# ScalarE makes xn of the second norm, GpSimd gates the context base planes, and the x planes come in halves of knots

**Profiler page.** The page is one execution under the profiler, slowest core; times in us unless marked ns, Lnnn a source line. Parts: engine busy times, 40 slices in busy tenths (PEclk is TensorE's granted clock), DMA queues, the critical chain, the costliest instruction groups (busy, mean ns, idle before and its releaser), DMA issues.

```text
span 114.1 us, 2517 instructions; the slowest of 8 cores (110.6 to 114.1 us)
## 1 busy us (share of the span) xinstructions
PE 100.8 (88%) x883; PEld 78.4 (69%) x883; DVE 78.0 (68%) x251; ACT 67.4 (59%) x169; POOL 43.2 (38%) x58
## 2 busy tenths in 40 slices
PE   5999999999993798749999999789999899896891
PEld 2355767677892798649999987457777655664680
DVE  1907878938686149898690448498797687899721
ACT  5018996676864679419600003977698998992210
POOL 7140989999999999990000000000000000000000
PEclk9999999999999589985999999999999999999999
DMA  3899999999930000000000000000000000000001
GB/s 79 163 246 294 300 338 311 328 315 323 330 128 0 0 6 0 0 0 0 0 6 0 0 0 0 0 0 6 0 9 0 0 3 0 6 0 0 0 0 46
DMA packets 3180, 9.23 MB, mean 81 GB/s; under 512 B 352, under 2 KB 1632, under 8 KB 3168
## 3 DMA queue, kind: packets, MB, share of 16 engines
q1 hardware_dynamic: 3168, 9.08, 26.3%
HBM read 8.94 MB, written 0.13 MB: 80 GB/s over the span
## 4 chain that ended last, share of the span: by engine, by line
PE 62%; DVE 19%; ACT 12%; issue 4%; ACTq 0%; DVEq 0%
PE bank L938 11%; PE bank L334 9%; PE bank L943 7%; PE bank L183 7%; PE bank L452 7%; PE bank L420 6%; DVE norm_xn L230 4%; PE bank L363 3%; PE bank L987 3%; ACT exps L323 2%; PE bank L375 2%; ACT ctx_kan_u L504 2%; DVE ctx_kan_planes L548 1%; ACT ctx_kan_u L498 1%; ACT probs L344 1%
## 5 line engine op out<-in xcount | busy, mean ns | idle before, releaser
L732 POOL TENSOR_TENSOR spl<-spl,scaler 128x384 f32<-128x384 f32 x24 | 23.4, 1008 | 3.3 <-DMA spl<-in_spline 3.3
L334 PE MATMUL bank<-consts,exps 128*128 128x128 f32 x112 | 16.3, 278 | 1.1 <-ACT exps L323 0.8
L323 ACT ACTIVATE exps<-bank,cross_row_max 128x256 f32<-128x256 f32 x32 | 13.4, 482 | 5.1 <-DVE cross_row_max L463 5.0
L334 PEld LDWEIGHTS bank<-consts,exps 128*128 128x128 f32 x112 | 12.4, 141 | 4.6 <-ACT exps L323 3.2
L463 DVE CUSTOM_DVE_ANT_0 bank<-bank,mask_q 128x256 f32<-128x256 f32 x32 | 12.6, 455 | 3.1 <-PE bank L452 3.1
L348 DVE COPY probs<-bank 128x512 f32<-128x512 f32 x15 | 10.3, 688 | 5.8 <-PE bank L334 4.9
L323 ACT ACTIVATE exps<-bank,self_row_max 128x128 f32<-128x128 f32 (+1 forms) x32 | 11.2, 453 | 1.9 <-DVE self_row_max L430 1.9
L938 PE MATMUL bank<-ctx_kan_planes,spl 128*128 128x128 f32 x64 | 9.5, 296 | 0.4 <-issue 0.4
L183 PE MATMUL bank<-idle_in 128*128 128x512 bf16 x26 | 8.7, 498 | 1.2 <-DVE idle_in L1142 1.2
L344 ACT ACTIVATE probs<-bank 128x512 f32<-128x512 f32 x13 | 7.8, 599 | 2.7 <-PE bank L334 2.5
L938 PEld LDWEIGHTS bank<-ctx_kan_planes,spl 128*128 128x128 f32 x64 | 8.6, 209 | 0.7 <-issue 0.7
(11 more groups left out here) (135 smaller groups left out, 203.7 us busy)
## 6 DMA issues: line engine op xcount, KB each, us to landing
spl<-in_spline SPq DMA_DIRECT2D x6, 768.0 KB, 12.4
out_w<-in_out_w SPq DMA_DIRECT2D x1, 640.0 KB, 20.6
scaler<-in_scaler SPq DMA_DIRECT2D x3, 192.0 KB, 9.0
base<-in_base SPq DMA_DIRECT2D x1, 576.0 KB, 14.1
rope_c<-in_rope SPq DMA_DIRECT2D x1, 576.0 KB, 19.3
ffn_i<-in_ffn SPq DMA_DIRECT2D x1, 576.0 KB, 21.3
uniform<-in_uniform SPq DMA_DIRECT2D x1, 256.0 KB, 8.2
mask_q<-in_mask_q SPq DMA_DIRECT2D x1, 256.0 KB, 19.7
```

Of the source, the lines that this page charges most:

```text
L323: last = nc.scalar.activation(exps[u % len(exps)][:, g * w:(g + 1) * w], bank[:, g * w:(g + 1) * w], ACT.Exp, bias=self.row_max[t][:, h:h ...
L334: last = nc.tensor.transpose(banks[self.turn_bank[u]][:, b * P:(b + 1) * P], exps[u % len(exps)][:, b * P:(b + 1) * P], ident)
L732: nc.gpsimd.tensor_tensor(dst, kan_w(r, c), scaler[:, r], ALU.mult).then_inc(done, 1)
```

**Starting point.**

- time, median of 3: 115.4 us (115.3 to 116.66)
- profiled execution: time 115.89 us, span of its slowest core 114.1 us
- spans of the cores: 110.6 to 114.1 us
- PE busy: 100.8 us, 88% of the span
- DVE busy: 78.0 us, 68%
- ACT busy: 67.4 us, 59%
- POOL busy: 43.2 us, 38%, none of it past half of the span

**Reference program.**

```python
def reference(x, ctx, mask, ...):
    x = x + self_attention(layernorm(x), ...)            # 16 heads of 8, causal
    x = x + cross(layernorm(x), ctx, ctx, mask, ...)     # q, k, v = layernorm(x), ctx, ctx
    x = x + ffn(layernorm(x), ...)
    return x

def kan_linear(x, base_w, spline_w, spline_scaler):
    base = silu(x2) @ base_w.T
    bases = b_splines(x2, grid)                          # 8 cubic bases per feature
    spline = bases.reshape(n, -1) @ (spline_w * spline_scaler[..., None]).reshape(out, -1).T
    return base + spline

def cross(q, k, v, attn_mask, ...):
    qkv = kan_linear(concatenate((q, k, v), axis=2), qkv_base_w, qkv_spline_w, qkv_scaler)
    queries, keys, values = split_heads(qkv)
    scores = rope(queries) @ rope(keys).T / sqrt(8) + attn_mask
    return kan_linear(softmax(scores) @ values, out_base_w, out_spline_w, out_scaler)
```

**Modification.** Five things are changed together.

- xn of the second norm was the tenth VectorE step; now VectorE makes a one-column shift (minus mean times the inverse root) and ScalarE makes xn as Identity with this bias and the scale.
- The silu planes of the context are gated on GpSimd, in two operations each: (tanh + 1) * 0.5, then times ctx. The 0.5 had been in the weights, whose scaling by 0.5 is dropped for the context.
- The norm steps of tile 1 stand between the masks of the context's tile 1 and the first pieces of the x planes of tile 0.
- The x planes are made in two halves of two knots each. The two squares of a half share a bank, so VectorE's first cube waits for both squares.
- TensorE's order of products is changed: the transpose of xn of tile 0 stands behind the turn of the attention output of tile 1, that of tile 1 behind all context products.

```diff
--- before.py
+++ after.py
@@ -165,7 +165,7 @@
         small_w = sem("small_w")
         ctx_scaled = sem("ctx_scaled")
         ctx_v_scaled = sem("ctx_v_scaled")
-        base_summed = sem("base_summed")
+        gate_halved = sem("gate_halved")
         kan_w_ready = [sem(f"kan_w_ready{n}") for n in range(2)]
         out_w_ready = sem("out_w_ready")
         ffn_ready = sem("ffn_ready")
@@ -192,7 +192,7 @@
 
             def __init__(self, name, bank_of):
                 self.bank_of = bank_of
-                self.v = [sb(f"{name}_v{t}", [P, 15]) for t in range(NT)]
+                self.v = [sb(f"{name}_v{t}", [P, 16]) for t in range(NT)]
                 self.xn = [sb(f"{name}_xn{t}", [P, D]) for t in range(NT)]
                 self.xt = sb(f"{name}_xt", [P, NT, P])
                 self.step = [sem(f"{name}_step{t}") for t in range(NT)]
@@ -229,6 +229,18 @@
                 elif n == 9:
                     nc.vector.tensor_scalar(self.xn[t][:], x[:, t], mean, r2, ALU.subtract, ALU.mult).then_inc(self.normed.sem, 1)
 
+            def dve_shift(self, dve, t):
+
+                v = self.v[t]
+                dve.wait_ge(self.step[t], 9)
+                nc.vector.tensor_scalar(v[:, 15:16], v[:, 6:7], v[:, 14:15], -1.0, ALU.mult, ALU.mult).then_inc(self.step[t], 1)
+
+            def act_normed(self, act, t):
+
+                v = self.v[t]
+                act.wait_ge(self.step[t], 10)
+                nc.scalar.activation(self.xn[t][:], x[:, t], ACT.Identity, bias=v[:, 15:16], scale=v[:, 14:15]).then_inc(self.normed.sem, 1)
+
             def dve(self, dve, tiles):
 
                 for n in range(10):
@@ -482,6 +494,7 @@
                 self.tanh_out = event(name + "_tanh_out")
                 self.silu = event(name + "_silu")
                 self.masked = event(name + "_masked", NB)
+                self.shared_bank = name == "x_kan"
                 self.order = [k + n for k in range(NB // 2) for n in (0, NB // 2)] + [NB]
 
             def at(self, i):
@@ -523,7 +536,7 @@
             def dve_cubes(self, dve, t, i):
                 far, near = self.far[t][:, self.at(i)], self.near[t][:, self.at(i)]
                 far2, near2 = self.squares(t, i)
-                await_(dve, self.squared, t, 2 * i + 1)
+                await_(dve, self.squared, t, 2 * i + (2 if self.shared_bank else 1))
                 nc.vector.scalar_tensor_tensor(out=far, in0=far2, scalar=1.0 / 6.0, in1=far, op0=ALU.mult, op1=ALU.mult).then_inc(self.cubed.sem, 1)
                 await_(dve, self.squared, t, 2 * i + 2)
                 nc.vector.scalar_tensor_tensor(out=near2, in0=near2, scalar=4.0 / 6.0, in1=near, op0=ALU.mult, op1=ALU.mult).then_inc(self.cubed.sem, 1)
@@ -619,11 +632,15 @@
         def in_banks_of(*pairs):
             return lambda t, i: tuple(bank[:].rearrange("p (k q) -> p k q", k=4) for bank in pairs[t])
 
+        def in_halves_of(*pairs):
+
+            return lambda t, i: tuple(pairs[t][i][:, n * 2 * P:(n + 1) * 2 * P].rearrange("p (k q) -> p k q", k=2) for n in range(2))
+
         def in_planes(planes):
             return lambda t, i: (planes[t][:, 2 * i:2 * i + 2], planes[t][:, 4 + 2 * i:6 + 2 * i])
 
         ctx_kan = Splines("ctx_kan", lambda t: ctx_t[:, t * P:(t + 1) * P], lambda t: (ld["ctx"], 16), 1, in_banks_of((banks[6], banks[7]), (banks[4], banks[7])))
-        x_kan = Splines("x_kan", lambda t: norm2.xt[:, t], lambda t: (norm2.out.sem, t + 1), 1, in_banks_of((banks[1], banks[5]), (banks[4], banks[7])),
+        x_kan = Splines("x_kan", lambda t: norm2.xt[:, t], lambda t: (norm2.out.sem, t + 1), 2, in_halves_of((banks[1], banks[5]), (banks[4], banks[7])),
                         temps=(ctx_kan.u, ctx_kan.far, ctx_kan.near))
         out_kan = WholeSplines("out_kan", lambda t: cross.o_feat[:, t], lambda t: (cross.flipped_out.sem, t + 1), 2, in_planes(x_kan.planes),
                           temps=(ctx_kan.u, ctx_kan.far, ctx_kan.near), planes=ctx_kan.planes)
@@ -747,10 +764,19 @@
                             sum_ctx(4 * part + n - 1, planes[n - 1])
                     sum_ctx(4 * part + 3, planes[3])
                 pool.wait_ge(ld["base"], 16)
-                nc.gpsimd.tensor_tensor(base[:, 1], base[:, 1], base[:, 2], ALU.add).then_inc(base_summed, 1)
-                pool.wait_ge(base_summed, 1)
-                nc.gpsimd.tensor_scalar(kan_w(1, NB), base[:, 1], 0.5, None, ALU.mult).then_inc(kan_w_ready[1], 1)
-                for c in PLANE_ORDER:
+                nc.gpsimd.tensor_tensor(base[:, 1], base[:, 1], base[:, 2], ALU.add).then_inc(kan_w_ready[1], 1)
+
+                def gate_ctx(t):
+                    await_(pool, ctx_kan.tanh_out, t)
+                    plane = ctx_kan.planes[t][:, NB]
+                    nc.gpsimd.tensor_scalar(plane, plane, 1.0, 0.5, ALU.add, ALU.mult).then_inc(gate_halved, 1)
+                    pool.wait_ge(gate_halved, t + 1)
+                    nc.gpsimd.tensor_tensor(plane, plane, ctx_t[:, t * P:(t + 1) * P], ALU.mult).then_inc(ctx_kan.silu.sem, 1)
+
+                gate_ctx(0)
+                for n, c in enumerate(PLANE_ORDER):
+                    if n == 4:
+                        gate_ctx(1)
                     scale(0, c, kan_w(0, c), kan_w_ready[0])
                 nc.gpsimd.tensor_scalar(kan_w(0, NB), base[:, 0], 0.5, None, ALU.mult).then_inc(kan_w_ready[0], 1)
                 pool.wait_ge(ld["out"], 16)
@@ -831,24 +857,28 @@
                 self_att.act_copy(act, 10)
                 self_att.act_copy(act, 11)
                 ctx_kan.act_fold(act, 1, 0)
-                norm2.act(act, 0)
+                norm2.act_normed(act, 0)
                 ctx_kan.act_distance(act, 1, 0)
                 self_att.act_values(act, 1)
                 ctx_kan.act_clip(act, 1, 0)
                 self_att.act_flip_out(act, 1)
                 ctx_kan.act_square(act, 1, 0)
+                norm2.act(act, 0)
                 ctx_kan.act_tanh(act, 1)
-                x_kan.act_fold(act, 0, 0)
-                x_kan.act_distance(act, 0, 0)
-                x_kan.act_clip(act, 0, 0)
-                x_kan.act_square(act, 0, 0)
+                for i in range(2):
+                    x_kan.act_fold(act, 0, i)
+                    x_kan.act_distance(act, 0, i)
+                    x_kan.act_clip(act, 0, i)
+                    x_kan.act_square(act, 0, i)
                 x_kan.act_tanh(act, 0)
+                norm2.act_normed(act, 1)
                 norm2.act(act, 1)
-                x_kan.act_fold(act, 1, 0)
-                x_kan.act_distance(act, 1, 0)
-                x_kan.act_clip(act, 1, 0)
                 act.wait_ge(ctx_kan.masked.sem, 2 * NB)
-                x_kan.act_square(act, 1, 0)
+                for i in range(2):
+                    x_kan.act_fold(act, 1, i)
+                    x_kan.act_distance(act, 1, i)
+                    x_kan.act_clip(act, 1, i)
+                    x_kan.act_square(act, 1, i)
                 x_kan.act_tanh(act, 1)
                 for t in range(NT):
                     cross_keys_out(t)
@@ -1044,18 +1074,18 @@
                 ctx_products(0, range(4, 5), v=False)
                 self_att.pe_values(pe, 1, 2)
                 self_att.pe_values(pe, 1, 3)
+                ctx_products(0, range(5, 7), v=False)
+                self_att.pe_turn_out(pe, 1)
                 norm2.pe(pe, 0)
-                ctx_products(0, range(5, 6), v=False)
-                self_att.pe_turn_out(pe, 1)
-                ctx_products(0, range(6, 8), v=False)
+                ctx_products(0, range(7, 8), v=False)
                 self_att.pe_flip(pe, 1)
-                ctx_products(0, range(8, 9), v=False)
-                ctx_products(0, range(0, 2), qk=False)
+                ctx_products(0, range(0, 4), qk=False)
                 project_out(1)
-                ctx_products(0, range(2, 9), qk=False)
+                ctx_products(0, range(4, 8), qk=False)
+                ctx_products(0, range(8, 9))
                 ctx_products(1, range(0, 9), v=False)
+                ctx_products(1, range(0, 9), qk=False)
                 norm2.pe(pe, 1)
-                ctx_products(1, range(0, 9), qk=False)
                 x_products(0, range(0, 9), v=False)
                 x_products(1, range(0, 7), v=False)
                 rotate(0)
@@ -1168,20 +1198,36 @@
                 self_att.dve_max(dve, 11)
                 residual(0, self_proj, proj_bank[0], x2_added)
                 self_att.dve_copy(dve, 9)
-                norm2.dve(dve, [0])
-                ctx_kan.dve_silu(dve, 0)
+                for n in range(9):
+                    norm2.dve_step(dve, 0, n)
+                norm2.dve_shift(dve, 0)
                 self_att.dve_divide(dve, 1)
                 ctx_kan.dve_cubes(dve, 1, 0)
                 ctx_kan.dve_spline(dve, 1, 0)
                 ctx_kan.dve_masks(dve, 1, 0, (0, 1))
                 residual(1, self_proj, proj_bank[1], x2_added)
-                ctx_kan.dve_masks(dve, 1, 0, (2, 3))
```

(28 more changed lines are left out.)

**Estimate beforehand.** No engine is full; TensorE stands still for one chain: self attention, residual, layer norm of each tile, spline planes. Gains of 1.6 and 2.1 us take 110.6 to about 107; 107 + 1.3 + 1.0 = 109.3 us, range 107.4 to 112.2.

**Outcome.** New time over old: 0.961, so faster.

The changed kernel takes 111.16 us (median of 4 executions, 111.13 to 111.34) against 115.74 us for the kernel before on the same chip (4 executions): a ratio of 0.961, 95% interval 0.955 to 0.967. The profiled execution took 111.13 us with a span of 109.3 us, so the time stands 1.8 us over the span; for the kernel before it is also 1.8 (115.89 and 114.1).

The account below looks back on a forecast made before the run.

Parts of the forecast that it names:

- the direction: Whole kernel: the change makes it faster, chance 0.92; within 2% 0.06, slower 0.02.
- the first step: Tile 0's xn on ScalarE behind the first folds: o_lane copy and what hangs on it about 1.6 us earlier.
- a core at full clock was to reach 107 us: Whole kernel, core without clock loss: from 110.6 to about 107 us.
- norm_xt of tile 1 was to come 1.6 us earlier: Second norm, tile 1: norm_xt at 47.2 instead of 48.8 us, about 1.6 us earlier.
- The halves were to give 2.1 us: x planes of tile 1 in halves: TensorE's 28 products end near 54.8 instead of 58.5, 2.1 us more gain.
- the 3.5 us between the slowest core and one at full clock: Slowest core, 114.1 us at clock 0.970: 3.5 us lost to 1.2 GHz stretches behind idle TensorE.
- An allowance of 1.0 us for clock lost: TensorE's clock: most cores keep 2.4 GHz, part of the loss stays on one of eight; 1.0 us added.
- The offset from span to time: Whole kernel: the time stands 1.3 us over the span.
- The gates on GpSimd: Context silu planes: two gates of about 0.9 us each replace a 1.2 us scaling, ending before their planes are used.

**Why the prediction was right on the time and wrong on the way.**

**Main cause.** The time fell from 115.7 to 111.2 us (ratio 0.961, interval 0.955 to 0.967) because TensorE no longer stands behind VectorE operations that wait for GpSimd. In the kernel before, xn of the second norm (the normalized x, made by VectorE with its operands in SBUF) took 1.6 to 2.9 us for tile 0 and, on five of eight cores, 2.0 to 2.2 us for tile 1, ending each time when GpSimd's run of operations paused; masks of the same size with one operand in PSUM took 0.22 us each in the midst of such a run, and ScalarE made xn in 0.48 to 0.49 us.

From the last value products of the self attention to the end of the first 28 query and key products of x tile 1, a core at full clock needed 25.3 us before (32.98 to 58.28) and 23.35 us after (33.59 to 56.94): 1.95 us. Half of it, 0.95 us, lies ahead of norm_xt of tile 1 (the turned xn), and 1.0 us behind it, where the halves act. The slowest core had needed 28.4 us for the same stretch (33.29 to 61.71), 3.1 us more than the core at full clock. Together that is 5.1 us, and the span of the slowest core fell by 4.8 us (114.1 to 109.3). The 3.1 us are a cascade that had hit most cores: TensorE's waits for tile 0 let its clock fall, the core came to xn and the silu of tile 1 about 1.3 us later, there it met GpSimd's run of 3.3 us, waited, and on the slowest core the clock fell a second time. After the change all clocks are 0.999 to 1.000 and all spans 108.5 to 109.3 us. VectorE still meets GpSimd's run, with the silu plane of x tile 0 (1.39 us instead of 0.28 on the slowest core), but at a point where TensorE has other products to do.

What each part is worth by itself is known only in part. Taken out of the changed kernel, xn on ScalarE costs nothing, the gates on GpSimd 0.9 to 1.4 us, the halves 2.1 to 2.7 us (by the ratio and by the time). The new order alone was not run, nor the halves alone, so their shares in the kernel before are not shown.

The Trainium skill, "SBUF — State Buffer", section "Who interferes with whom", says that VectorE and GpSimd share a pair of SBUF ports as an exclusive lock, taken by whoever issues first for a whole instruction, and that VectorE contends there when both its inputs are in SBUF or a tensor_scalar runs in a two-port mode. The trace agrees on who waits: xn is a tensor_scalar, the silu has two inputs in SBUF, the masks one in PSUM. It differs in length: with idle matmuls added to the kernel before, xn took 3.36 us on one core, through all of a run of eight GpSimd instructions of 0.42 us each, not through one.

**Right: the direction, and most of the first step.** The prediction placed o_lane of tile 1 (ScalarE's copy of the last self attention products) about 1.6 us earlier. Measured from the same value products it came 1.7 us earlier (37.02 to 35.91 on the clocks of two cores that stand 0.6 us apart).

**Wrong: the credit for it.** The prediction gave it to moving xn to ScalarE. With xn of both tiles put back on VectorE in the changed kernel the time stays at 111.23 us. The order and the gates on GpSimd do it as well: ScalarE's copy of norm_xt no longer stands ahead of o_lane, and tile 1's xn starts 0.9 to 2.2 us ahead of GpSimd's run. With xn moved alone in the kernel before, six cores had spans of 109.0 to 109.2 us, but the time was 115.2 us, since on the other two the clock fell for tile 0 and the silu of tile 1 then waited for GpSimd (1.83 and 2.18 us).

**Wrong: a core at full clock was to reach 107 us; it reached 108.5 to 109.3.** Two terms were mis-sized: together they were to give 3.7 us of path and gave 1.95.
- norm_xt of tile 1 was to come 1.6 us earlier, at 47.2 us. Measured from the same value products it came 0.95 us earlier. xn was ready at about 46.5, but TensorE turns it only behind all value products of the context, at 47.6, and norm_xt was written at 47.9 to 48.2. The engine's own order was read as if nothing stood ahead of the turn. With the turn moved ahead of five of the nine value products of tile 1, norm_xt comes 2.0 us earlier than before the change and the kernel takes 109.94 us, 1.2 us less.
- The halves were to give 2.1 us. They give 1.05 us of path: the 28 products end 9.3 us behind the turn of xn instead of 10.4. From start to start, ScalarE's distance and clip steps over 128x256 take 0.40 to 0.54 us where 128x512 takes 0.61 to 0.75, so two halves take 5.4 us instead of 4.4, and TensorE still waits 0.78 and 0.62 us. The prediction took the fixed costs of the extra instructions as contained in its 2.1 us, and that was the error.

**Wrong, and opposite: clock and offset.** The prediction put the 3.5 us between the slowest core and one at full clock down to TensorE's lower clock; part of it was the wait for GpSimd in xn of tile 1. An allowance of 1.0 us for clock lost on one of eight cores was not needed; it was 0. The offset from span to time was taken as 1.3 us, from a median beside the span of another execution; in one and the same execution it is 1.8 us before and after. These two make 0.5 us less than was added, against a span 2.3 us longer than forecast: 107 + 1.3 + 1.0 was 109.3, measured is 109.3 + 1.8 = 111.1, 1.9 above, inside the range of 107.4 to 112.2. That the time fell inside it owes something to luck: with the credit misplaced and both gains of the path too large, the width of the range, 4.8 us, kept it there.

**What the halves do besides.** With whole x planes in the changed kernel TensorE waits 2.71 us ahead of tile 1, the clock falls to half on six of eight cores (28 products in 4.74 to 5.02 instead of 3.39 us), and the time is 113.9 us. The prediction counted them as path alone. The wait comes from the new order, which turns xn behind all value products: with whole planes in the old order TensorE waited 0.64 us there.

**What the clock did not do.** With idle matmuls in all three waits of the kernel before, the clock held through tile 0 on all cores, and the time stayed at 115.9 us: on three cores xn of tile 1 took 3.3 us, waiting for GpSimd. So the clock is one link of the cascade and not its cause.

**The gates on GpSimd.** In the changed kernel they end at least 2.2 us before TensorE uses their planes, so that part of the prediction was right. With them back on VectorE the kernel took 112.6 us in two executions, 1.4 us more than the changed one, of which 0.92 us is TensorE's wait for the silu plane of tile 1. How often the silu meets GpSimd's run there stays open: in two more executions one core had a span of 116.1 and 116.6 us, and no trace of these exists. A placement of the silu at another point of VectorE's order was not tried.

**What to carry to other kernels.**

When a small VectorE operation takes several times what its shape costs elsewhere, lay GpSimd's timeline beside it: if it ends where a GpSimd run pauses, change the order or the engine of either one, and look at every core, since the slowest of eight sets the time and the others may show the same operation at 0.45 us. Before counting an earlier input as a gain, read what stands ahead of its consumer in the consumer's own queue; here 1.1 us lay there. Splitting a chain in halves pays the fixed part of every instruction twice, but it can be worth more than its path if it breaks a wait that would let TensorE's clock fall.

**What the runs showed of the hardware that was not expected.**

- A VectorE tensor_scalar or scalar_tensor_tensor on SBUF operands of 128x128 took 0.28 to 0.56 us or, meeting a run of GpSimd tensor_tensor operations, anything to 3.71 us (the silu of tile 0 with xn moved alone, core 4). Beside GpSimd's tensor_scalar operations the silu took 0.28 to 0.32 us on all eight cores (gates back on VectorE), and xn 0.35 and 0.54 us on the two cores where it began wholly beside them (xn back on VectorE).
- Begun within 0.1 us behind the start of the run, the same xn took 0.45 us on one core and 3.33 us on another of the same execution (kernel before with idle matmuls, cores 6 and 5).
- TensorE kept 2.4 GHz across waits of 0.78 and 0.62 us on all cores. Behind one of 2.71 us it fell to 1.2 GHz on six of eight, and across the two waits of 0.78 and 1.01 us around tile 0 (xn moved alone) on two of eight. The length of the wait does not decide: in the kernel before, core 2 fell with waits of 1.09 and 1.01 us and core 4 did not with 1.81 and 1.01.
